# First expert layer of a mixture of experts with the weight blocks stationary, its result turned

**Profile.** How to read it: one execution, slowest core, us unless ns; L and a number is a source line. 1 busy time by engine, 2 the same in 40 slices (tenths; PEclk the granted TensorE clock), 3 DMA queues, 4 the chain that set the end, 5 groups by cost and what they waited for, 6 DMA issues and landing times.

```text
span 1762.4 us, 26597 instructions
## 1 busy us (share of the span) xinstructions
PE 1681.5 (95%) x9281; PEld 868.5 (49%) x9281; DVE 969.5 (55%) x1911; ACT 536.0 (30%) x716; POOL 464.7 (26%) x424
## 2 busy tenths in 40 slices
PE   8999999999999999999999999999999899999980
PEld 4454444444455544455555554444445655545540
DVE  6666877865668743468784664434444433333326
ACT  4442332333345520033331233411111122222215
POOL 2211111148855447600000000012332122122213
PEclk9999999999999999999999999999999999999995
DMA  6210110134301024401123577655557587589436
GB/s 245 76 49 25 49 48 25 48 134 142 120 25 49 24 96 144 126 25 49 54 92 121 193 250 276 239 191 191 192 210 265 214 284 225 144 282 301 91 54 245
DMA packets 72353, 247.36 MB, mean 140 GB/s; under 512 B 11968, under 2 KB 12224, under 8 KB 72256
## 3 DMA queue, kind: packets, MB, share of 16 engines
q1 hardware_dynamic: 47920, 173.77, 27.5%
q0 software_dynamic: 24336, 72.29, 14.2%
HBM read 166.03 MB, written 79.99 MB: 140 GB/s over the span
## 4 chain that ended last, share of the span: by engine, by line
PE 84%; POOL 6%; issue 4%; DMA 3%; DVE 3%; ACT 1%; SPq 0%; DVEq 0%; POOLq 0%; ACTq 0%
PE ps L834 15%; PE ps L836 15%; PE ps L835 15%; PE ps L1100 5%; POOL bucket_rows L637 4%; PE ps L844 3%; PE ps L1252 3%; PE ps L1253 2%; PE ps L1254 2%; PE ps L1189 2%; PE ps L1188 2%; PE ps L1079 2%; PE ps L1084 2%; PE ps L1266 2%; PE ps L1267 2%
## 5 line engine op out<-in xcount | busy, mean ns | idle before, releaser
L834 PE MATMUL ps<-wslot,act_hi 128*128 128x512 f16 x1280 | 485.6, 379 | 2.5 <-DVE wslot L1589 1.6
L835 PE MATMUL ps<-wslot,act_hi 128*128 128x512 f16 x1280 | 485.4, 379 | 0.0
L836 PE MATMUL ps<-wslot,act_lo 128*128 128x512 f16 x1280 | 485.4, 379 | 0.0
L836 PEld LDWEIGHTS ps<-wslot,act_lo 128*128 128x128 f16 (+1 forms) x1280 | 125.3, 98 | 151.3 <-issue 0.5
L834 PEld LDWEIGHTS ps<-wslot,act_hi 128*128 128x128 f16 (+1 forms) x1280 | 125.4, 98 | 142.1 <-DVE wslot L1589 1.8
L835 PEld LDWEIGHTS ps<-wslot,act_hi 128*128 128x128 f16 (+1 forms) x1280 | 125.4, 98 | 139.2 <-issue 0.6
L637 POOL DMA_INDIRECT bucket_rows<-pay,idx x157 | 173.7, 1107 | 46.5 <-issue 46.2
L630 POOL TENSOR_TENSOR nrm<-ssq,half_pow 128x8 f32<-128x8 f32 x40 | 77.1, 1927 | 236.4 <-DVE ssq L1837 236.1
L801 POOL DMA_INDIRECT sums<-yo,sum_i x27 | 42.9, 1589 | 257.8 <-DVE yo L2220 238.1
L1589 DVE SCALAR_TENSOR_TENSOR wslot<-stage,wslot 128x1024 f16<-128x1024 f32 (+1 forms) x72 | 84.9, 1220 | 11.8 <-ACT wslot L1314 11.7
L1314 ACT ACTIVATE wslot<-stage 128x1024 f32 (+1 forms) x72 | 71.8, 1045 | 52.3 <-PE ps L836 52.1
(11 more groups left out here) (339 smaller groups left out, 2825.1 us busy)
## 6 DMA issues: line engine op xcount, KB each, us to landing
stage<-in_weights SPq DMA_DIRECT2D x72, 512.0 KB, 4.2
expert_slots<-expert_w SPq DMA_DIRECT2D x8, 4096.0 KB, 18.9
z_prep_in<-in_weights SPq DMA_DIRECT2D x20, 512.0 KB, 5.6
expert_w<-z_prep_out SPq DMA_DIRECT2D x20, 512.0 KB, 3.0
f_prep_in<-in_weights SPq DMA_DIRECT2D x18, 512.0 KB, 9.4
expert_w<-f_prep_out SPq DMA_DIRECT2D x18, 512.0 KB, 5.2
agg_prep_in<-in_weights SPq DMA_DIRECT2D x16, 512.0 KB, 6.7
expert_w<-agg_prep_out SPq DMA_DIRECT2D x16, 512.0 KB, 5.9
```

Source lines behind the costliest of these rows:

```text
L834: pe.matmul(ps[:, b, :], lh, w_at(s, pos, 0, 0, 512), start=(pos == 0), stop=False)
L835: pe.matmul(ps[:, b, :], lh, w_at(s, pos, 1, 0, 512), start=False, stop=False)
L836: m = pe.matmul(ps[:, b, :], ll, w_at(s, pos, 0, 0, 512), start=False, stop=(pos == KC - 1))
```

**Timings so far.**

| | us |
|---|---|
| median of 3 runs (lowest to highest) | 1766.57 (1765.52 to 1767.05) |
| the profiled execution | 1763.87 |
| its span in the profile | 1762.4 |
| TensorE matmul busy in the span | 1681.5 (95%) |
| VectorE busy | 969.5 (55%) |
| ScalarE busy | 536.0 (30%) |
| GpSimd busy | 464.7 (26%) |
| first expert product, first matmul of tile 0 | starts at 1388.39 |
| second expert product of the last tile, first matmul | starts at 1707.48 |

**Computes.**

```python
flat = hidden_states.reshape(-1, h)                 # 1250 x 1024
logits = flat @ router_w.T + router_b
topk_vals, topk_idx = jax.lax.top_k(logits, TOP_K)  # TOP_K = 2
topk_w = jax.nn.softmax(topk_vals, axis=-1)
...
for e in range(n_exp):                              # 8 experts
    cw = jnp.sum(jnp.where(topk_idx == e, topk_w, 0.0), axis=-1)
    y = jax.nn.gelu(flat @ w1[e].T + b1[e], approximate=False)   # 1024 -> 512
    y = y @ w2[e].T + b2[e]                                      # 512 -> 1024
    out = out + y * cw[:, None]
out = out.reshape(b, s, h) + hidden_states
return _layernorm(out, ln_w, ln_b)
```

**Patch.** The first expert product is computed turned: the 128x128 blocks of w1 become the stationary operand and the turned tile the moving one, so the 512 outputs lie in four groups of 128 partitions and the nodes along the free axis. The bias is then one value per partition and goes into ScalarE's GELU, four calls per tile, one per block, straight out of PSUM; VectorE copies the 128x4 biases of the tile's expert to a fixed place (`b1_now`). The GELU's result already stands as the second product wants it, so `turn_gelu` is gone, and the split reads SBUF instead of PSUM. The biases come from a host-side layout of 128x4 per expert instead of a row broadcast to all partitions.

```diff
--- before.py
+++ after.py
@@ -128,7 +128,8 @@
 
         wslot = put("wslot", [P, 16, 2, D], F16, r_slot)
         stage = put("stage", [P, 2, D], F32, r_stage)
-        b1s = put("b1s", [P, SLOTS, FF], F32, r_stage)
+        b1s = put("b1s", [P, SLOTS, FF // P], F32, r_stage)
+        b1_now = put("b1_now", [P, 2, FF // P], F32, r_stage + 4 * SLOTS * FF)
 
         half_bytes = 2 * 4 * 4096
         expert_slots = put("expert_slots", [P, 8 * SLOTS, 2, D], F16, r_slot - half_bytes)
@@ -285,8 +286,7 @@
         xg = w("xg", [P, 4, D])
         xT_hi_t = w("xT_hi", [P, 2, KC, P], F16)
         xT_lo_t = w("xT_lo", [P, 2, KC, P], F16)
-        g_in = w("g_in", [P, 2, FF])
-        g32 = w("g32", [P, 2, FF])
+        g32 = w("g32", [P, 2, FF // P, P])
         gelu_hi = w("gelu_hi", [P, 2, 4, P], F16)
         gelu_lo = w("gelu_lo", [P, 2, 4, P], F16)
         w = Work(r_adj, r2)
@@ -332,7 +332,7 @@
             s_ready s_biased s_out0 s_out1 s_in0 s_in1 a_ready a_scaled a_sum h_hi h_lo f_s f_g
             f_x1a f_x1 f_stat f_var f_rstd f_y f_T f_yhi f_ylo f_lg r_step r_exp r_const r_tot
             r_before experts_made r_1h nodes_ready nodes_made xg_in0 xg_in1 xg_in2 xg_in3 prep_hi prep_lo
-            ew_in eb1_in eb2_in w_made x_T xT_hi xT_lo g_ready g_biased g_gelu g_T g_hi g_lo y_ready y_evac yo_out0 yo_out1
+            ew_in eb1_in eb2_in w_made x_T xT_hi xT_lo g_ready b1_picked g_gelu g_hi g_lo y_ready y_evac yo_out0 yo_out1
             x1_plus e_w e_x prep_step passed res_in0 res_in1 res_out0 res_out1 rows_out0
             rows_out1 b2_weighed bias_in xin_in0 xin_in1 out0 out1 bsum_in""".split()
         S = {n: ctx.enter_context(nc.semaphore(n)) for n in names}
@@ -531,7 +531,7 @@
                 to = 8 * ((e + 1) % SLOTS)
                 sp.dma_start(expert_slots[:, to:to + 8].rearrange("p b h d -> p b (h d)"),
                              expert_w[8 * e:8 * e + 8].rearrange("b p d -> p b d")).then_inc(S["ew_in"], 16)
-                sp.dma_start(b1s[:, (e + 1) % SLOTS, :], b1[e].partition_broadcast(P)).then_inc(S["eb1_in"], 16)
+                sp.dma_start(b1s[:, (e + 1) % SLOTS, :], b1[e]).then_inc(S["eb1_in"], 16)
 
             def expert_made(e):
 
@@ -1236,22 +1236,24 @@
                     pe.wait_ge(S["xT_lo"], t)
                 transposes(1, xg[:, t % 4, :]).then_inc(S["x_T"], 1)
 
-            def block_of(at, k, part, c0):
-
-                return expert_slots[:, ds(8 * at + k, 1), part, c0:c0 + 512].rearrange("p a d -> p (a d)")
+            def block_of(at, k, part, c0, n=512):
+
+                return expert_slots[:, ds(8 * at + k, 1), part, c0:c0 + n].rearrange("p a d -> p (a d)")
 
             def first_product(t, at):
 
                 pe.wait_ge(S["w_made"], tile_value(pe, tile_u, t))
                 pe.wait_ge(S["xT_lo"], t + 1)
                 if t > 0:
-                    pe.wait_ge(S["g_biased"], t)
-                for k in range(KC):
-                    xh, xl = xT_hi_t[:, t % 2, k, :], xT_lo_t[:, t % 2, k, :]
-                    wh, wl = (block_of(at, k // 2, part, (k % 2) * 512) for part in (0, 1))
-                    pe.matmul(ps[:, 0, :], xh, wh, start=(k == 0), stop=False)
-                    pe.matmul(ps[:, 0, :], xh, wl, start=False, stop=False)
-                    m = pe.matmul(ps[:, 0, :], xl, wh, start=False, stop=(k == KC - 1))
+                    pe.wait_ge(S["g_gelu"], t)
+                for f in range(FF // P):
+                    out = ps[:, 0, f * P:f * P + P]
+                    for k in range(KC):
+                        xh, xl = xT_hi_t[:, t % 2, k, :], xT_lo_t[:, t % 2, k, :]
+                        wh, wl = (block_of(at, k // 2, part, (k % 2) * 512 + f * P, P) for part in (0, 1))
+                        pe.matmul(out, wh, xh, start=(k == 0), stop=False)
+                        pe.matmul(out, wh, xl, start=False, stop=False)
+                        m = pe.matmul(out, wl, xh, start=False, stop=(k == KC - 1))
                 m.then_inc(S["g_ready"], 1)
 
             def second_product(t, at):
@@ -1268,16 +1270,6 @@
                         m = pe.matmul(ps[:, 3 + hh, :], gl, wh, start=False, stop=(k == 3))
                 m.then_inc(S["y_ready"], 1)
 
-            def turn_gelu(t):
-
-                pe.wait_ge(S["g_gelu"], t + 1)
-                if t > 0:
-                    pe.wait_ge(S["g_lo"], t)
-                for k in range(4):
-                    m = pe.matmul(ps[:, 5, k * P:(k + 1) * P], g32[:, t % 2, k * P:(k + 1) * P], ident[:],
-                                  start=True, stop=True, is_transpose=True)
-                m.then_inc(S["g_T"], 1)
-
             keep_busy(24, idle_w, idle_x)
             turn(0)
             keep_busy(16, idle_w, idle_x)
@@ -1288,11 +1280,8 @@
                 if t + 1 < MOE_TILES:
                     turn(t + 1)
                     at.append(tile_value(pe, tile_p, t + 1))
-                if t == 1:
-                    turn_gelu(0)
                 if t > 0:
                     second_product(t - 1, at[t - 1])
-                    turn_gelu(t)
             second_product(MOE_TILES - 1, at[-1])
 
 
@@ -1530,15 +1519,20 @@
             def expert_tile(t):
                 if t + 1 < MOE_TILES:
                     turned(t + 1)
-                act.wait_ge(S["g_biased"], t + 1)
-                act.activation(g32[:, t % 2, :], g_in[:, t % 2, :], ACT.Gelu).then_inc(S["g_gelu"], 1)
+                act.wait_ge(S["b1_picked"], t + 1)
+                if t > 1:
+                    act.wait_ge(S["g_lo"], t - 1)
+                for f in range(FF // P):
+                    m = act.activation(g32[:, t % 2, f, :], ps[:, 0, f * P:f * P + P], ACT.Gelu,
+                                       bias=b1_now[:, t % 2, f:f + 1], scale=1.0 / (SW * SX))
+                m.then_inc(S["g_gelu"], 1)
                 at = tile_value(act, tile_p, t)
                 if t > 1:
                     act.wait_ge(S["y_evac"], t - 1)
                 act.activation(b2_cw[:, t % 2, :], b2s[:, ds(at, 1), :].rearrange("p a d -> p (a d)"), ACT.Copy,
                                scale=cw_slot[:, t:t + 1]).then_inc(S["b2_weighed"], 1)
-                act.wait_ge(S["g_T"], t + 1)
-                act.activation(gelu_hi[:, t % 2].rearrange("p k n -> p (k n)"), ps[:, 5, :], ACT.Copy, scale=SX)\
+                act.wait_ge(S["g_gelu"], t + 1)
+                act.activation(gelu_hi[:, t % 2], g32[:, t % 2], ACT.Copy, scale=SX)\
                     .then_inc(S["g_hi"], 1)
 
             turned(0)
@@ -2225,16 +2219,14 @@
                 dve.wait_ge(S["g_ready"], t + 1)
                 if t > 1:
                     dve.wait_ge(S["g_gelu"], t - 1)
-                dve.scalar_tensor_tensor(g_in[:, t % 2, :], ps[:, 0, :], 1.0 / (SW * SX),
-                                         b1s[:, ds(at, 1), :].rearrange("p a d -> p (a d)"), ALU.mult, ALU.add)\
-                    .then_inc(S["g_biased"], 1)
+                dve.tensor_copy(b1_now[:, t % 2, :], b1s[:, ds(at, 1), :].rearrange("p a d -> p (a d)"))\
+                    .then_inc(S["b1_picked"], 1)
                 if t + 1 < MOE_TILES:
                     turned(t + 1)
                 if t > 0:
                     weighted(t - 1)
                 dve.wait_ge(S["g_hi"], t + 1)
-                dve.scalar_tensor_tensor(gelu_lo[:, t % 2].rearrange("p k n -> p (k n)"), ps[:, 5, :], SX,
-                                         gelu_hi[:, t % 2].rearrange("p k n -> p (k n)"), ALU.mult, ALU.subtract)\
+                dve.scalar_tensor_tensor(gelu_lo[:, t % 2], g32[:, t % 2], SX, gelu_hi[:, t % 2], ALU.mult, ALU.subtract)\
                     .then_inc(S["g_lo"], 1)
 
             turned(0)
@@ -2333,7 +2325,7 @@
         "rows": np.stack([g["mix_bq"], g["mix_bk"][0], g["mix_bk"][1], g["mix_bv"][0], g["mix_bv"][1], g["gnn_b1"],
                           g["mix_bo"], g["ffn_ln_w"], g["ffn_ln_b"]]),
         "cols": np.stack([columns(g["gnn_b0"]), columns(g["mix_ln_g"]), columns(g["mix_ln_b"])], axis=1),
-        "b1": g["ffn_b1"],
+        "b1": g["ffn_b1"].reshape(EXPERTS, FF // P, P).transpose(0, 2, 1),
         "router": g["ffn_router_w"].T.reshape(KC, P, EXPERTS).transpose(1, 0, 2),
         "router_b": g["ffn_router_b"], "b2": g["ffn_b2"],
     }
```

**Predicted.** TensorE bounds the kernel, its sequencer pacing the changed first product: +13 us over 26 tiles, +3.4 us in the first tile, some 2 us back at the end, summed to +14 us, 1780 us, range 1755 to 1800 us.

**Outcome.** Slower: a run takes 2.1% more time than it did.

The changed kernel takes 1802.68 us (median of 4 runs, 1799.79 to 1804.74) against 1766.05 us: ratio 1.0213, 95% interval 1.0201 to 1.0225, slower by 36.6 us. The profiled executions differ by 38.9 us in span (1801.3 against 1762.4).

What follows compares the result with a forecast made beforehand.

Steps and rivals of the forecast that it cites:

- The array's own work: First product: cut into 96 matmuls of 128 columns, it streams in 5.36 us, 0.18 us more than now.
- The sequencer's pace: First product: TensorE's sequencer passes a group of three matmuls in 0.27 us, so 32 groups take 8.6 us to issue.
- Where the issue can start: First product: issue can't start before the next tile's xT_lo, 3.35 us after that tile's transposes began.
- the forecast's loop: Each tile: 8.6 + 3.35 + 0.2 = 12.2 us, 0.5 us more than 11.67, over 26 tiles +13 us.
- The end: Last tile: the change gives back some 2 us.
- Tile 0: First tile: its first product adds 8.6 - 5.2 = 3.4 us.
- The way to the other side: First product: sequencer passes groups in under 0.25 us or gets ahead, streaming sets the pace, 1757 us; chance of faster 0.27.

**Why the direction was right and the size was wrong.**

The forecast was 1780 us, 14 us more than before; the changed kernel took 1802.7 us, 36.6 us more.

The main cause of the 36.6 us: the first product has 64 register addresses a tile instead of 16, TensorE's sequencer needs some 0.13 us for each, and so it passes a group of three matmuls in 0.26 us while the array could take one every 0.167 us. With the addresses taken away and the same 96 matmuls left, the kernel took 1761.8 us instead of 1802.7; with the split alone put into the kernel before, it took 1815.1 us.

- **The array's own work, right.** Forecast: 96 narrow matmuls stream in 5.36 us, 0.056 us each. The rows after show starts 0.056 us apart wherever the sequencer is ahead, at a granted clock of 1.00. The Trainium skill, "TensorE: Matmul & The Clock Gate", section "Wait — 56ns, not 53.3ns?", gives 55.6 ns for 128 columns on a warm array; by that number, the trace agrees.
- **The sequencer's pace, right.** Forecast: 0.27 us a group, from one place in the kernel before where the sequencer started empty. The changed kernel shows 0.26, and a third address brought a group to 0.40 us (kernel 1897.1 us). By the Trainium skill, "Perfetto Trace Analysis", section "Sequencer Loop", a sequencer pushes engine instructions into a queue and carries out control instructions itself. The profile lists the address instructions under the sequencer ("PEldq"), so they fit the second kind.
- **Where the issue can start, wrong, and the step that failed.** Forecast: the sequencer stands until xT_lo comes, 3.35 us after the transposes, then issues all 32 groups without a pause (8.6 us), so a tile lasts 12.2 us. Measured: 13.17 us in the steady tiles. The sequencer can't run ahead of the array without limit, and the forecast had no term for that. In one steady tile it starts at 1504.2 us behind xT_lo, but when the array starts the first product at 1506.65 it has passed only 6 groups, 18 matmuls: from 1505.4 us on, while wide matmuls of 0.216 us still stream, it is let on only at their pace, one group in 0.65 us (the hold). So xT_lo is not what a steady tile waits for, and has about 1.0 us to spare: 0.60 us more before it left the steady tiles as they were (kernel 1802.1 us), 1.67 us more made them 0.64 us longer (13.81 us, the kernel 19.3 us more). A loop rebuilt from that last run gives 12.15 us, and the first two tile periods, which have no second product and so no wide matmuls ahead of the narrow ones, last 11.96 and 12.15 us: there the forecast's loop is what happens.
- **What the hold was worth.** In the 24 tile periods after the first two it adds 1.0 us each, 24 us, and the forecast was 22.7 us short; the rest nearly cancels out. The profiled executions differ by 38.9 us, 24.5 more than the 14.4 to which the forecast's terms add up. The end below adds 3.7 us beyond the forecast, and the first product of the last tile 1 us; against that the kernel before had two long periods, 13.79 us (a wait for the split of the GELU result) and 13.74 us (a wait for expert weights), together 4.2 us that the slower changed kernel didn't have.
- **The limit could be seen before.** The forecast took 0.27 us a group from the start of the stage, where the array had already started 9 matmuls when the sequencer had passed 21, so only 12 lay between them. In a steady tile of the kernel before, where the array starts the first product at 1471.08, the address instructions ahead of it come every (1471.1 - 1468.4) / 6 = 0.45 us on average, and 6 groups are passed when it starts, as in the changed kernel:

```profile
L1252 PEldq FUSED_REGOPS  x7: 46/60/60, 1468.4 to 1471.1; - x7
```

- **The right form of the sum:** a tile is the second product (5.18 us), the transposes (0.90), and the 26 groups that are left when the array arrives, 26 x 0.266 = 6.9 us with the 0.133 us an address that the run with a third address gave: 13.0 us against 13.17 measured.
- **Tile 0, right.** Forecast: its first product takes 3.4 us more; 8.33 - 5.19 = 3.1 us.
- **The end, wrong by 4 us.** Forecast: the last tile gives back 2 us. It costs 1.7 us more. Taking the GELU transposes away did not let the last second product start earlier: it starts 7.43 us after the start of the one before it (1744.64 - 1737.21), in the kernel before 7.42 us (1707.48 - 1700.06). In both kernels VectorE first weighs the previous tile's result (`yo`) and only then makes the `gelu_lo` for which TensorE waits; the first two lines are the kernel before, the other three the changed one:

```profile
1705.44 1.28 DVE L2220 SCALAR_TENSOR_TENSOR yo<-ps,cw_y,b_cw 128x1024 f32<-128x1024 f32 x1 [4.38 <-PE ps L1268]
1706.64 0.68 DVE L2236 SCALAR_TENSOR_TENSOR gelu_lo<-ps,gelu_hi 128x512 f16<-128x512 f32 x1
```

```profile
1742.60 1.28 DVE L2214 SCALAR_TENSOR_TENSOR yo<-ps,cw_y,b_cw 128x1024 f32<-128x1024 f32 x1 [5.09 <-PE ps L1270]
1743.80 0.68 DVE L2229 SCALAR_TENSOR_TENSOR gelu_lo<-g,gelu_hi 128x512 f16<-128x512 f32 x1
PE ps L1268 <- DVE gelu_lo L2229: 2.1, 1, 2.1
```

  Then this product runs partly at half clock, and takes 7.04 us instead of 5.35. The first line is a window of it in the changed kernel, with the granted clock 0.50 (1.2 GHz); the second is the whole product in the run with xT_lo 1.67 us later, at 1.00:

```profile
1745.60:1748.80 3.20, 3.20 (x9) 1.08 (x8) 0.00 (x0) 0.00 (x0) 0.31 (x1) 0.50 0.78 101
1767.12:1772.47 5.35, 5.35 (x24) 2.32 (x24) 0.00 (x0) 0.00 (x0) 1.27 (x1) 1.00 0.60 98
```

  In the kernel before it ran wholly at 1.00 after an idle time of 1.64 us. The length of the idle time alone doesn't decide it: TensorE had been idle for 2.08 us in both executions above. In the runs with no address, with one address and with xT_lo 0.60 us later this product too took 7.04 us, in the run with a third address, after 2.05 us of idle time, it did not. What decides it stays open.
- **The way to the other side** (the array sets the pace, forecast 1757 us) was real but not taken: with no or one address a group, the kernel takes 1761.8 us, 0.14% or 2.4 us less than the kernel before beside it (1764.2 us). That is all that removing 108 transposes and a pass of VectorE was worth in these runs. By streaming alone it would be 27 x (0.44 - 0.18) = 7 us; the profiled executions show tiles of 11.8 us and more among those of 11.42, and the half clock at the end (1.7 us).

**What to carry to other kernels.**

Where operand addresses come from registers, count them as a resource of the engine's sequencer, beside the array's time: work per address is what matters, and cutting a matmul of 512 columns into four of 128 quarters it. Here none and one in a group of three narrow matmuls gave the same time (1761.8 and 1761.9 us), two and three gave 1802.7 and 1897.1 us, while the profile of the changed kernel says "PE 96%" and names no wait in the steady tiles; the distance between starts of neighbouring matmuls shows it. And when a sum lets the sequencer run ahead through a long stretch, look in the profile of the kernel before how many matmuls it was really ahead when the array arrived: here it was 18, and behind wide matmuls it got on at their pace.

**What the runs showed of the hardware that was not expected.**

- The sequencer got only 18 matmuls ahead (6 groups, each matmul with its weight load) before it was held to the array's pace: in the changed kernel, in the kernel before, and with one address a group instead of two. So the limit doesn't go by the number of addresses. The Trainium skill, "TensorE: Matmul & The Clock Gate", section "Architectural detail: the array is 16× 32×32, not 1× 128×128", gives a queue depth of 64 for TensorE; by that, with two instructions a matmul, 32 matmuls would fit (an estimate from the page). The rows show about half of that, and the measurement decides for this kernel; what makes up the difference was not tested.
- The cover that this gives depends on width: 18 matmuls of 512 columns are 18 x 0.216 = 3.9 us of array time, of 128 columns 18 x 0.056 = 1.0 us. That would fit the tiles of 11.8 us beside those of 11.42 in the runs with no and with one address, where the array now and then waited for the sequencer between the products; it was not tested.
- The address costs about the same in a weight load (0.26 us a group with two addresses in the changed kernel) and in the moving operand (0.27 us with the split alone put into the kernel before).
